# A transformer layer and an attention layer on one core: the denominators' exponentials added in threes by GpSimd in the attention's second half, and x loaded into the residual's own buffer

## The diff under test

In the second half (g == 1) GpSimd adds the exponentials of key tiles 1 and 2 onto those of tile 0, and of 4 and 5 onto those of 3, head by head, in place. TensorE runs the ones' matmuls for a sum of three tiles at key tiles 3 and 6, and for the single tiles 6 and 7. `pr` grows from two steps to three, with an order of its own for the slots, and ScalarE waits for the adds where a slot was read by one. The norm's additions on GpSimd are put between the adds. `xin` is gone: x is loaded into `y`, once the next image's `k` staged there has been copied out, and the projection's residual is added in place; one scratch tile moves from `y` to `xc`.

```diff
@@ buffers and slots
-        xin = sb("xin", [P, CT, N])
-        pr = sb("pr", [P, 4, 2, CH])
+        pr = sb("pr", [P, 6, 2, CH])
-            return {(0, 0): y[:, 0, 0:CH], (1, 1): y[:, 0, CH:2 * CH]}.get((g, n), sq[:, 0, CH:2 * CH])
+            return {(0, 0): y[:, 0, 0:CH], (1, 1): xc[:, 0, CH:2 * CH]}.get((g, n), sq[:, 0, CH:2 * CH])
+        def slot(t):
+            return ((0, 1, 2, 1, 2, 0, 2, 0)[t % KT] + t // KT) % 3
         def probabilities(unit):
-            return pr[:, unit // 2 % 4, unit % 2, :]
+            return pr[:, 2 * slot(unit // G) + unit % G // 2, unit % 2, :]
+        def sums_before(n, triple, k, j):
+            return ((n * 2 + triple) * 2 + k - 1) * G + j
@@ SyncE, image
                     stack0()
+                    for j in range(G):
+                        wait_stacked(sp, it + 1, 0, j)
+                else:
+                    sp.wait_ge(y_free, it * CT * DMA + 1)
+                sp.dma_start(y[:, :, :], x[bass.ds(it, 1), :, :].rearrange("a (t p) n -> p (a t) n", p=P)
+                             ).then_inc(x_loaded, DMA)
...
-                    following = x[bass.ds(it + 1, 1), :, :].rearrange("a (t p) n -> p (a t) n", p=P)
-                    sp.dma_start(xin[:, :, :], following).then_inc(x_loaded, DMA)
@@ GpSimd
+            def add_exps(it, n, triple, k):
+                first = STEPS + n * KT + 3 * triple
+                pool.wait_ge(pv_done, it * PV + first + 1)
+                for j in range(G):
+                    done = it * SUMS + sums_before(n, triple, k, j)
+                    if k == 2:
+                        pool.wait_ge(exps_added, done - G + 1)
+                    pool.wait_ge(exp_done, it * EXPS + (first + k) * G + j + 1)
+                    total = probabilities(first * G + j)
+                    nc.gpsimd.tensor_tensor(total, total, probabilities((first + k) * G + j), ALU.add
+                                            ).then_inc(exps_added, 1)
...
                 for n in range(NCH):
-                    pool.wait_ge(ring_read, uses_up_to(pl, it, ("proj", n, CT - 1)))
-                    add_inputs(1, it, n)
-                    add_squares(1, it, n)
+                    for triple in range(2):
+                        add_exps(it, n, triple, 1)
+                        if (n, triple) == (1, 1):
+                            add_squares(1, it, 0)
+                        add_exps(it, n, triple, 2)
+                        if (n, triple) == (1, 0):
+                            pool.wait_ge(ring_read, uses_up_to(pl, it, ("proj", 0, CT - 1)))
+                            add_inputs(1, it, 0)
+                pool.wait_ge(ring_read, uses_up_to(pl, it, ("proj", 1, CT - 1)))
+                add_inputs(1, it, 1)
+                add_squares(1, it, 1)
@@ TensorE, step_pv
                 for j in range(G):
-                    pe.matmul(att_o[j * DH:j * DH + DH, :], vals[:, kt, (G * g + j) * DH:(G * g + j + 1) * DH],
-                              probabilities(unit + j), start=kt == 0, stop=kt == KT - 1)
-                for j in range(G):
-                    last = pe.matmul(att_d[j * DH:j * DH + DH, :], ones[:, :],
+                    last = pe.matmul(att_o[j * DH:j * DH + DH, :], vals[:, kt, (G * g + j) * DH:(G * g + j + 1) * DH],
                                      probabilities(unit + j), start=kt == 0, stop=kt == KT - 1)
+                def denominators(unit, start):
+                    for j in range(G):
+                        last = pe.matmul(att_d[j * DH:j * DH + DH, :], ones[:, :],
+                                         probabilities(unit + j), start=start, stop=kt == KT - 1)
+                    return last
+                if g == 1 and kt in (3, 6):
+                    pe.wait_ge(exps_added, it * SUMS + sums_before(n, kt // 3 - 1, 2, G - 1) + 1)
+                    last = denominators(unit - 3 * G, kt == 3)
+                if g == 0 or kt >= 6:
+                    last = denominators(unit, kt == 0)
                 last.then_inc(pv_done, 1)
@@ ScalarE, head_exp
-                if unit >= 2 * G:
-                    sc.wait_ge(pv_done, it * PV + unit // G - 1)
-                elif pl.previous:
+                t, j = unit // G, unit % G
+                if t >= 3:
+                    u = max(u for u in range(t) if slot(u) == slot(t))
+                    k = u % KT
+                    holds_sum = u >= STEPS and k in (0, 3)
+                    sc.wait_ge(pv_done, it * PV + u + (4 if holds_sum else 1))
+                    if u >= STEPS and k in (1, 2, 4, 5):
+                        sc.wait_ge(exps_added, it * SUMS + sums_before((u - STEPS) // KT, k // 3, k % 3, j) + 1)
+                elif t < 2 and pl.previous:
                     sc.wait_ge(pv_done, it * PV - 3 + unit // 2)
@@ VectorE, the projection's residual
-                    V.scalar_tensor_tensor(out=y[:, m, columns(n)], in0=bank,
-                                           scalar=bias[:, B_PROJ + m:B_PROJ + m + 1], in1=xin[:, m, columns(n)],
+                    V.scalar_tensor_tensor(out=y[:, m, columns(n)], in0=bank,
+                                           scalar=bias[:, B_PROJ + m:B_PROJ + m + 1], in1=y[:, m, columns(n)],
                                            op0=ALU.add, op1=ALU.add).then_inc(ring_read, 1)
```

More of the change, by code:

```diff
@@ L98, in attention_layers @@
     ITEMS = G * KT
+    SUMS = NCH * 4 * G
     STACK = 6 * DMA
@@ L284, in attention_layers @@
         pv_done = sem("pv_done")
+        exps_added = sem("exps_added")
         vals_ready = sem("vals_ready")
@@ L419, in image @@
                     stack0()
+                    for j in range(G):
[4 more added lines that the diff above has]
+                             ).then_inc(x_loaded, DMA)
+                if pl.more:
                     place_negm(pl, it, 0)
@@ L441, in _ @@
             sp.wait_ge(weights_ready, 1)
-            for dst, signal in ((xc, x_next_loaded), (xin, x_loaded)):
-                sp.dma_start(dst[:, :, :], x[0, :, :].rearrange("(t p) n -> p t n", p=P)).then_inc(signal, DMA)
+            sp.dma_start(xc[:, :, :], x[0, :, :].rearrange("(t p) n -> p t n", p=P)).then_inc(x_next_loaded, DMA)
             sp.wait_ge(ring_read, uses_up_to(FIRST, 0, ("k0", NCH - 1)))
@@ L916, in sums_copy, with den_recip @@
                 nc.scalar.copy(sq[:, :, 0:CH], lin[:, 2, :, :]).then_inc(sums_copied, 1)
-            def den_recip(it, g, n):
+            def den_recip(pl, it, g, n):
                 k = it * 4 + 2 * g + n
@@ L923, in den_recip @@
                     sc.wait_ge(y_free, it * CT * DMA + 1)
+                elif (g, n) == (1, 1) and pl.more:
+                    for j in range(G):
+                        wait_stacked(sc, it + 1, 0, j)
                 nc.scalar.activation(guess(g, n), den, ACT.Ln).then_inc(den_log, 1)
@@ L971, in beside @@
                     if when == guess_at:
-                        den_recip(it, g, n)
+                        den_recip(pl, it, g, n)
                     elif when == split_at:
@@ L1007, in image @@
                 norm_hi(pl, it, 1, 0)
-                den_recip(it, 1, 1)
+                den_recip(pl, it, 1, 1)
                 if pl.more:
@@ L1185, in take @@
                     if n == 0 and m == 0:
[L1186 to L1189, removed]
                         ve.wait_ge(x_loaded, it * DMA + DMA)
```

## The computation

```python
# layer 0, for each of 16 images: x_flat is [1024, 256]
x_ln = layer_norm(x_flat, g1, beta1)
q, k, v = to_heads(split(x_ln @ w_qkv.T))             # 8 heads of 32
attn = softmax(q @ k.T * 32 ** -0.5)                  # [8, 1024, 1024]
y = x_flat + heads(attn @ v) @ w_proj.T + b_proj
y = y + relu(layer_norm(y, g2, beta2) @ w1.T + b1) @ w2.T + b2
# layer 1
f, g, h = wf @ y + bf, wg @ y + bg, wh @ y + bh       # [32, 1024] each
out = (wv @ (h @ softmax(f.T @ g).T) + bv) * gamma + y
```

## Baseline

| | before |
|---|---|
| time, median of 3 | 4070.55 us |
| time of the profiled execution | 4061.78 us |
| its span | 4059.8 us |
| mean granted TensorE clock | 0.978 |
| TensorE matmuls (PE) busy | 3845.4 us, 95% |
| VectorE (DVE) busy | 2527.1 us, 62% |
| ScalarE (ACT) busy | 2098.9 us, 52% |
| GpSimd (POOL) busy | 429.5 us, 11% |
| denominators' matmuls, L675 | 4096, 539.5 us |
| exponentials, L902 | 2048, 602 ns each |
| reductions of maxima from `maxp`, L1156 | 1680, 684 ns each |
| chain that ended last | PE 81%, DVE 10%, ACT 4%, issue 2%, POOL 1% |

### Its profile

The page is one execution under the profiler, slowest core; times in us unless marked ns, Lnnn a source line. Parts: engine busy times, 40 slices in busy tenths (PEclk is TensorE's granted clock), DMA queues, the critical chain, the costliest instruction groups (busy, mean ns, idle before and its releaser), DMA issues.

```text
span 4059.8 us, 51297 instructions
## 1 busy us (share of the span) xinstructions
PE 3845.4 (95%) x19892; PEld 2112.4 (52%) x19892; DVE 2527.1 (62%) x3730; ACT 2098.9 (52%) x3377; POOL 429.5 (11%) x330
## 2 busy tenths in 40 slices
PE   3899999999999999999999999999999999999987
PEld 3446464464645546464464645546464464645534
DVE  2765766657666565766657666565766657666534
ACT  1254655546465454655546455454655546455463
POOL 2110202001020110201001020110202001020000
PEclk9799999999999999999999999999999999999998
DMA  2211201112020211101112021211101111021100
GB/s 66 61 32 45 50 22 42 32 45 50 22 53 22 63 32 45 50 22 42 32 45 50 22 51 24 63 32 45 50 22 42 32 45 50 22 51 25 52 1 11
DMA packets 55202, 158.54 MB, mean 39 GB/s; under 512 B 14800, under 2 KB 17584, under 8 KB 54960
## 3 DMA queue, kind: packets, MB, share of 16 engines
q1 hardware_dynamic: 54960, 155.26, 14.5%
HBM read 36.91 MB, written 16.78 MB: 13 GB/s over the span
## 4 chain that ended last, share of the span: by engine, by line
PE 81%; DVE 10%; ACT 4%; issue 2%; POOL 1%; DMA 0%; SPq 0%; ACTq 0%; DVEq 0%
PE lin L561 13%; PE lin L672 12%; PE lin L675 10%; PE lin L650 10%; PE maxp L614 10%; PE lin L694 9%; DVE mx L1156 6%; PE lin L614 4%; PE maxp L561 3%; PE lin L813 3%; PE lin L580 2%; ACT pr L902 2%; PE lin L658 2%; DVE sq L1135 1%; PE maxp L622 1%
## 5 line engine op out<-in xcount | busy, mean ns | idle before, releaser
L902 ACT ACTIVATE pr<-lin 128x512 f32<-128x512 f32 x2048 | 1075.3, 602 | 799.9 <-PE lin L650 797.5
L1156 DVE TENSOR_REDUCE mx<-maxp 128x1 f32<-128x512 f32 x1680 | 1103.3, 684 | 516.8 <-PE maxp L614 513.2
L650 PE MATMUL lin<-qs,ks 97*128 97x512 f32 x2048 | 779.9, 428 | 64.5 <-ACT pr L902 59.2
L614 PE MATMUL maxp<-ks,qs 96*128 96x512 f32 x1680 | 731.4, 456 | 36.9 <-DVE mx L1156 29.9
L1156 DVE TENSOR_REDUCE mx<-lin 128x1 f32<-128x512 f32 x624 | 425.0, 681 | 218.2 <-PE lin L614 215.9
L650 PEld LDWEIGHTS lin<-qs,ks 97*128 97x128 f32 x2048 | 383.8, 190 | 331.4 <-ACT pr L902 212.4
L672 PE MATMUL lin<-pr,vals 128*32 128x512 f32 x4096 | 549.1, 608 | 0.0
L675 PE MATMUL lin<-pr,ones 128*32 128x512 f32 x4096 | 539.5, 599 | 0.0
L614 PEld LDWEIGHTS maxp<-ks,qs 96*128 96x128 f32 x1680 | 322.9, 196 | 411.0 <-DVE mx L1156 313.1
L561 PE MATMUL lin<-act,w_s 128*128 128x512 f32 x1536 | 377.6, 400 | 3.4 <-DVE act L1228 3.4
L561 PEld LDWEIGHTS lin<-act,w_s 128*128 128x128 f32 x1536 | 287.9, 188 | 82.0 <-issue 13.1
(11 more groups left out here) (145 smaller groups left out, 3936.6 us busy)
## 6 DMA issues: line engine op xcount, KB each, us to landing
qs<-xc SPq DMA_DIRECT2D x192, 128.0 KB, 2.4
ks<-y SPq DMA_DIRECT2D x192, 128.0 KB, 2.4
qs<-act SPq DMA_DIRECT2D x192, 128.0 KB, 2.3
ks<-act SPq DMA_DIRECT2D x192, 128.0 KB, 2.4
xc<-in_x SPq DMA_DIRECT2D x16, 1024.0 KB, 5.0
xin<-in_x SPq DMA_DIRECT2D x16, 1024.0 KB, 7.1
out_y<-y SPq DMA_DIRECT2D x32, 512.0 KB, 2.8
xc<-in_w SPq DMA_DIRECT2D x2, 512.0 KB, 4.6
```

Source lines behind the costliest of these rows:

```text
L614: last = pe.matmul(bank, q[:, t * P:t * P + P], k[:, columns(n)], start=True, stop=True)
L650: pe.matmul(score_banks[unit % 3], ks[0:NEG + 1, h, kt * P:kt * P + P], qs[0:NEG + 1, h, columns(n)], start=True, stop=True).then_inc(scor ...
L902: nc.scalar.activation(probabilities(unit), score_banks[unit % 3], ACT.Exp, scale=SCALE).then_inc(exp_done, 1)
L1156: V.tensor_reduce(mx[:, n, item:item + 1], bank, AX.X, ALU.max).then_inc(ring_read, 1)
```

## A guess before measuring

GpSimd's additions were to take back most of TensorE's saving, leaving 0.7 + 2.4 = 3.1 us an image, less about 1.5 for the clock. Fifteen images give 24 us, the last loses about 6: 4052 us, range 4000 to 4110.

## Measured

Run time went up by 0.8%.

The change made the kernel slower: 4100.58 us (median of 4 runs, 4094.84 to 4110.69) against 4068.22 us for the kernel before on the same chip (4 runs); the ratio is 1.008, with a 95% interval of 1.0061 to 1.0100. About 32 us were lost, 2 us an image.

A forecast was written before the change was run, and what follows sets the result against it.

The forecast's parts named there:

- The price of the two engines meeting: GpSimd's additions in the second half: 1.46 us each beside VectorE's SBUF work, 1.26 undisturbed; about 1.5 us for quotient operations.
- The additions' pace: Second half's first chunk: 16 adds take 20.5 us and TensorE waits, so 26.1 us to tile 6's end against 26.8.
- TensorE's own saving: Second half: dropped blocks of denominators' matmuls save TensorE alone 8 x 0.97 = 7.8 us an image.
- The second chunk: Second half: 2.9 us kept up to tile 3's end, then 13.8 us against 13.3; gain 2.4 us an image.
- The clock: TensorE's granted clock, 0.978 in the mean, falls a little after the new waits, taking about 1.5 us off.
- The last image: Last image, without maxima: its steps are shorter than the adds allow, so it loses about 6 us.
- x in the residual's buffer and the exponentials' new slots: Buffer changes: the moved load of x has many steps of slack, and the exponentials' buffers are free in time.
- The strongest way to the other side: Every add takes 1.46 us or more, both chunks lengthen by about 5 us in all, 4115 us; slower had chance 0.30.

## Review

### Why the prediction was wrong

The prediction said 4052 us, somewhat faster, with 4000 to 4110 as range and 0.54 for faster. Measured were 4100.6 us and a ratio of 1.008 (1.0061 to 1.0100).

The main cause of the slowdown: GpSimd's new additions read SBUF at the same time as VectorE's operations with two SBUF inputs and hold those up. In the second half's first chunk (from its first value matmul to that of the next chunk, as a mean of the images 2 to 15) three VectorE operations, which divide the first half's second result by its denominators, went from 0.68 us each to 1.15, 1.81 and 1.78 us; VectorE gave PSUM banks back late, TensorE stood 4.0 instead of 1.6 us and ran 6.8 us of the chunk at 1.2 GHz, and the chunk went from 34.66 to 37.44 us. With the additions taken out, and TensorE's work left as thin as in the change, the kernel took 4000.4 us and the chunk 32.45 us. With memsets in the additions' place, which write and do not read, it took 3998.3 us and the VectorE operations 0.69 us. With the one sum undone that meets the three operations it took 4043.8 us. With all additions kept and only these three operations shortened to 8 of their 512 columns it took 4033.8 us, and the chunk 32.41 us, as short as without any addition.

Step by step:

- The price of the two engines meeting was put on GpSimd alone: 1.46 us for an addition instead of 1.26, or 1.5 us in all for the chunk. This step failed. GpSimd's additions were 1.35 us in the mean, and 1.44 us in the sum that meets the three operations, as forecast; VectorE lost 2.7 us (0.47 + 1.13 + 1.10) in the chunk that has least room for it, with five or six reductions a step, and the chunk cost 5.0 us (37.44 against 32.45 without additions).

  The trace of the kernel before held two GpSimd additions that took 2.92 us beside VectorE's work on SBUF and 2.52 us otherwise; that was read as a price for GpSimd only. In that trace the operation of VectorE with two SBUF inputs had started at 704.80 us, 0.15 us ahead of GpSimd's additions, and kept its 0.68 us, so GpSimd alone paid; beside the faster pair VectorE had an operation on SBUF as well (683.73 us), with one input there and one in PSUM. In the changed kernel GpSimd's additions stand back to back (eight in 11.27 us), so VectorE's operations come while one is under way, and wait for its end: the second of the three came at 742.36 us, during the addition from 742.34 to 743.61, and ended at 744.17. The addition behind it then took 1.71 us, so both engines pay.

  The Trainium skill states the rule, in SBUF — State Buffer, "Who interferes with whom": a VectorE instruction with two SBUF inputs contends with a GpSimd instruction that reads SBUF, not with one that only writes, and `tensor_reduce` does not contend. These runs agree with the first two parts: 1.15 to 1.81 us beside additions, 0.69 us beside memsets. The reductions kept 0.68 us beside additions, but they read PSUM here, so the third part is not tested on SBUF.
- The additions' pace was to bound the first chunk, with TensorE waiting for the sums and nearly all of the gain gone. The chain was well sized (eight additions took 11.3 and 10.0 us, 10.3 were forecast), but it seldom ended last: in the whole kernel weight loads waited 17.0 us for the sums, and matmuls 1.8 us, in two waits in the last image. VectorE had delayed TensorE by more than that already.
- TensorE's own saving was taken as 8 x 0.97 = 7.8 us an image. Without the additions it was 4.2 us (67 us in all): a dropped block shortened a clean step by 0.87 us, but the first three steps of the chunk only by 0.36, 0.63 and 0.58 us; short waits for exponentials and for VectorE stand there, which explain a part of it. So even without contention the change was worth about 1.7%.
- The second chunk was to gain 2.4 us an image and gained 0.65. Without additions it would have gained 2.0. One quotient operation of 1.38 us instead of 0.68 (0.95 or 1.79 us from image to image) meets additions there as well; TensorE waits 0.39 or 0.65 us for VectorE behind it, and that step is 0.80 us longer (4.80 against 4.00). And in the timeline the norm's own addition on GpSimd stands behind four of the exponentials': it ends at 795.54 us, and the matmul for the variance that reads it starts at 795.69 us after TensorE stood for 0.72 us. (The view of waits puts this down to a reduction of VectorE that ended at 795.58 us; but the bank that the matmul writes had been read by 794.27 us.) The step in which that matmul stands is 0.67 us longer than without the additions (4.67 against 4.00).
- The clock was to fall a little behind the new waits, for 1.5 us an image. It fell more: 6.8 us at 1.2 GHz in the first chunk of each image, none before, which is up to 3.4 us of matmul work given up. It began behind TensorE's wait of 1.57 us for VectorE. Neither the additions alone (all ones' matmuls kept, 4109.4 us) nor the thin work alone (4000.4 us) had a half-clock stretch there, and at most 1.2 us of one at the chunk's end in some images; only both together had it. With the additions alone the wait was shorter, 1.22 us, so whether the longer wait or the thinner work decides stays open.
- The last image, which has no maxima in its second half, was to lose 6 us because its steps are shorter than the additions allow. Its first chunk lost 6.0 us (29.9 to 35.9), and its second gained 3.4, so the loss was under 3. In the first chunk a matmul did wait for a sum, 1.41 us, but 17 us of it also ran at 1.2 GHz (granted clock 0.76 instead of 0.99), and its quotient operations took 1.65 to 1.78 us: that this one chunk lost about the forecast 6 us is in part luck.
- That x in the residual's buffer and the exponentials' new slots cost nothing was right: with them alone the kernel took 4069.3 us, a ratio of 1.0006 (0.9996 to 1.0015).

The strongest way to the other side was named at 4115 us, near the measured time, but for another reason: slower additions and not a slower VectorE. That 4100.6 us lies between the two forecasts is no merit of either mechanism.

Summed up: 4.2 us an image saved on TensorE, 5.0 us lost to the additions in the first chunk and 1.4 us in the second, which makes 2.2 us net, 14 times; the last image adds nearly 3. That is 33 us; 32 were measured.

### What to carry to other kernels

Before work moves to an idle GpSimd, list what VectorE runs at the same time. If it has operations with two SBUF inputs and GpSimd reads SBUF, either engine can pay, and the one that matters is the one nearer to the critical path: here 2.7 us of VectorE's time cost 5.0 us of the chunk, while TensorE's matmuls waited only 1.8 us in the whole kernel for GpSimd's sums. Offload where VectorE only reduces or evacuates PSUM at that time (undoing the one sum that met the quotients turned 0.8% slower into 0.6% faster), and count a dropped matmul block at what the next wait leaves of it, not at its length.

### What the runs showed of the hardware

A VectorE operation with two SBUF inputs that comes during an addition of GpSimd waits for that addition's end, whatever its own length. On 8 columns, three of them came at 729.25, 731.00 and 732.33 us, took 0.62, 0.15 and 1.27 us, and ended 0.03, 0.06 and 0.03 us behind the end of the addition that was under way (729.85, 731.09 and 733.57 us). On 512 columns they ended 0.55 us behind that end, and the addition behind them took 1.7 us instead of 1.28 (63 operations of the changed kernel). GpSimd's memset of 128x512 float32 took 0.53 us, and did not slow VectorE's operations.

In the first chunk TensorE fell to 1.2 GHz for 6.8 us where a wait of 1.57 us for VectorE and thinner work came together; behind the same place it stayed at 2.4 GHz with the additions and all ones' matmuls (a wait of 1.22 us) and with the thinner work without additions (no such wait).
